# A DLRM tower on one core: other points for the Relus, the last tile's MLP, the picked fields and the transposes

## The diff under test

It alters six things. Three of the tiles pick 4 fields instead of 5 and gather the fifth, so that there are 440 gathers in 220 pairs instead of 437 in 219, and 72 picks instead of 75. Outside the last tile the slots are taken two at a time: both pairs are transposed in one run (and their copies stand first on VectorE and ScalarE), and the rest of both slots follows. The Relus stand ahead of the Gram and pick copies of their slot on ScalarE, and the third layer stands at slot 8 instead of 7. The last tile's Gram shares come one slot after their transposes instead of two. The last tile's first layer accumulates in other PSUM banks, ahead of the third layer of the tile before; each of its four blocks has a Relu and a signal of its own, and the second layer takes the blocks one by one. The last second-layer Relu is split between ScalarE and VectorE.

```diff
-PICKED = [0] + 15 * [5]
+PICKED = [0] + 3 * [5, 5, 5, 4] + 3 * [5]
-LAST_LAG = 2
+LAST_LAG = 1
 PICK_AT = {4: [6, 8, 9, 11], 5: [6, 8, 9, 11, 12]}
-LAYER3_AT = 7
+LAYER3_AT = 8
+    def turns():
+        together = (first_pair(LAST) + 1) // 2
+        return [(2 * m, 2 * m + 1) for m in range(together)] + [(q,) for q in range(2 * together, NQ)]
+        def last_layer1(b):
+            return tr_ps[:, b, 0, 0, :]
+        def last_layer2(b):
+            return pick_ps[:, 0, :] if b else mlp_ps[:, 0, :]
+        last_layer3_ps = gram_ps[:, 1, 0:P // NF, :].rearrange("p g j -> p (g j)")
# TensorE
+            def last_layer2_step(k):
+                if k == 0:
+                    pe.wait_ge(y_copied, LAST)
+                pe.wait_ge(last_h1_ready, k + 1)
+                low_half = nc.tensor.matmul(last_layer2(0), w2_sb[:, k, 0:P], h1[:, k, :],
+                                            start=(k == 0), stop=(k == KH - 1))
+                high_half = nc.tensor.matmul(last_layer2(1), w2_sb[:, k, P:H2], h1[:, k, :],
+                                             start=(k == 0), stop=(k == KH - 1))
...
-            for q in range(NQ):
-                transpose_pair(q)
-                t, i = place_of(q)
-                ... (shares, picks, layers of slot q)
+            for turn in turns():
+                for q in turn:
+                    transpose_pair(q)
+                for q in turn:
+                    t, i = place_of(q)
+                    ... (shares, picks, layers of slot q, as before)
             for due in shares_due(NQ):
                 multiply(*due)
             layer2(LAST - 1)
+            plain_layer1(LAST, 0)
             layer3(LAST - 1)
-            for b in range(KH):
-                plain_layer1(LAST, b)
-            layer2(LAST)
-            layer3(LAST)
+            for k in range(KH):
+                if k + 1 < KH:
+                    plain_layer1(LAST, k + 1)
+                last_layer2_step(k)
+            last_layer3()
# VectorE: the same turns, copy_pair first; at the end
             copy_y(LAST - 1)
+            last_relu2_high()
             copy_y(LAST)
# ScalarE
-            for q in range(NQ):
-                if q % 2 == 1:
-                    copy_pair(q)
-                t, i = place_of(q)
-                ... (copies of dots, parts of the tables, copies of picks)
-                if t >= 2 and i == max(LAYER1_AT) + 1:
-                    relu1(t - 2)
-                if t >= 2 and i == LAYER2_AT + 1:
-                    relu2(t - 2)
-                if t == LAST and i == PLAIN_LAYER1_AT[-1]:
-                    relu1(t - 1)
+            for turn in turns():
+                for q in turn:
+                    if q % 2 == 1:
+                        copy_pair(q)
+                for q in turn:
+                    t, i = place_of(q)
+                    if t >= 2 and i == max(LAYER1_AT) + 1:
+                        relu1(t - 2)
+                    if t >= 2 and i == LAYER2_AT + 1:
+                        relu2(t - 2)
+                    if t == LAST and i == PLAIN_LAYER1_AT[-1] + 1:
+                        relu1(t - 1)
+                    ... (copies of dots, parts of the tables, copies of picks)
...
             relu2(LAST - 1)
-            relu1(LAST)
-            relu2(LAST)
+            for b in range(KH):
+                last_relu1(b)
+            last_relu2_low()
```

More of the change, by code:

```diff
@@ L234, in dlrm_tower @@
         h2_ready = sem("h2_ready")
+        last_h1_ready = sem("last_h1_ready")
+        last_layer2_low_done = sem("last_layer2_low_done")
+        last_layer2_high_done = sem("last_layer2_high_done")
+        last_h2_low_ready = sem("last_h2_low_ready")
+        last_h2_high_ready = sem("last_h2_high_ready")
         layer3_done = sem("layer3_done")
@@ L423, in plain_layer1 @@
                     pe.wait_ge(last_loaded, 32)
-                    pe.wait_ge(y_copied, t)
+                    if t < LAST:
+                        pe.wait_ge(y_copied, t)
+                    else:
+                        pe.wait_ge(copied_even, (NQ + 1) // 2)
+                        pe.wait_ge(copied_odd, NQ // 2)
+                summed = mlp_ps[:, b, :] if t < LAST else last_layer1(b)
                 for j in range(NJP):
-                    last = nc.tensor.matmul(mlp_ps[:, b, :], w1_last_sb[:, j, b * P:(b + 1) * P], wide[:, t % 2, j, :],
+                    last = nc.tensor.matmul(summed, w1_last_sb[:, j, b * P:(b + 1) * P], wide[:, t % 2, j, :],
                                             start=(j == 0), stop=(j == NJP - 1))
@@ L443, in layer3 @@
                 last.then_inc(layer3_done, 1)
-            pe.wait_ge(ident_ready, 1)
-            for q in range(NQ):
-                transpose_pair(q)
-                t, i = place_of(q)
[L449 to L461, removed]
+            def last_layer2_step(k):
[6 more added lines that the diff above has]
+                                             start=(k == 0), stop=(k == KH - 1))
+                if k == KH - 1:
+                    low_half.then_inc(last_layer2_low_done, 1)
+                    high_half.then_inc(last_layer2_high_done, 1)
@@ new lines, in last_layer3 @@
+            def last_layer3():
+                pe.wait_ge(last_h2_low_ready, 1)
+                nc.tensor.matmul(last_layer3_ps, w3_sb[:, 0:1].to_broadcast([P, P]), h2[:, 0, :], start=True, stop=False)
+                pe.wait_ge(last_h2_high_ready, 1)
+                nc.tensor.matmul(last_layer3_ps, w3_sb[:, 1:2].to_broadcast([P, P]), h2[:, 1, :],
+                                 start=False, stop=True).then_inc(layer3_done, 1)
+            pe.wait_ge(ident_ready, 1)
+            for turn in turns():
[3 more added lines that the diff above has]
+                    t, i = place_of(q)
+                    for due in shares_due(q):
+                        multiply(*due)
+                    for u, f in picks_due(t, i):
+                        pick_rows(u, f)
+                    if t >= 2:
+                        for b in LAYER1_AT.get(i, []):
+                            layer1(t - 2, b)
+                        if i == LAYER2_AT:
+                            layer2(t - 2)
+                        if i == LAYER3_AT:
+                            layer3(t - 2)
+                    if t == LAST and i in PLAIN_LAYER1_AT:
+                        plain_layer1(t - 1, PLAIN_LAYER1_AT.index(i))
@@ L511, in copy_y, with last_relu2_high @@
                     dve.wait_ge(out_stored[t % 2], t // 2 * 16)
-                nc.vector.tensor_copy(y[:, t % 2, :], mlp_ps[0:1, 2, :]).then_inc(y_copied, 1)
+                summed = mlp_ps[0:1, 2, :] if t < LAST else last_layer3_ps[0:1, :]
+                nc.vector.tensor_copy(y[:, t % 2, :], summed).then_inc(y_copied, 1)
+            def last_relu2_high():
+                dve.wait_ge(last_layer2_high_done, 1)
+                nc.vector.tensor_scalar(h2[:, 1, :], last_layer2(1), b2_sb[:, 1:2], 0.0, ALU.add,
+                                        ALU.max).then_inc(last_h2_high_ready, 1)
             dve.wait_ge(base_loaded, 16)
@@ L522, in _ @@
             hots = 0
-            for q in range(NQ):
-                if q % 2 == 0:
-                    copy_pair(q)
-                t, i = place_of(q)
[L527 to L538, removed]
+            for turn in turns():
+                for q in turn:
+                    if q % 2 == 0:
+                        copy_pair(q)
+                for q in turn:
+                    t, i = place_of(q)
+                    for unit in units_done(q - 1):
+                        copy_dots(*unit, 0)
+                    for unit in units_done(q - 2):
+                        copy_dots(*unit, 1)
+                    if t == 0 and i in SPLIT_AT:
+                        split_table(2 * SPLIT_AT.index(i))
+                        split_table(2 * SPLIT_AT.index(i) + 1)
+                    while hots < len(pick_order) and pick_order[hots][0] <= q + HOT_LEAD:
+                        make_hot(hots)
+                        hots += 1
+                    if t >= 2 and i == LAYER3_AT + 1:
+                        copy_y(t - 2)
             for unit in units_done(NQ - 2):
@@ L588, in relu2, with last_relu1, last_relu2_low @@
                 last.then_inc(h2_ready, 1)
+            def last_relu1(b):
+                act.wait_ge(layer1_done, LAST * KH + b + 1)
+                nc.scalar.activation(h1[:, b, :], last_layer1(b), ACT.Relu, bias=b1_sb[:, b:b + 1]).then_inc(last_h1_ready, 1)
+            def last_relu2_low():
+                act.wait_ge(last_layer2_low_done, 1)
+                nc.scalar.activation(h2[:, 0, :], last_layer2(0), ACT.Relu, bias=b2_sb[:, 0:1]).then_inc(last_h2_low_ready, 1)
             act.dma_start(base[:, 0:STARTS[1]], table_base[:, 0:STARTS[1]]).then_inc(base_loaded, 16)
@@ L591, in _ @@
             act.dma_start(base[:, STARTS[1]:], table_base[:, STARTS[1]:]).then_inc(ids_loaded, 16)
-            for q in range(NQ):
-                if q % 2 == 1:
```

(23 more changed lines are left out.)

## The program it belongs to

```python
# B = 2048 samples, 32 fields, rows of 256 floats; all float32
e = jnp.stack([tbl_f[ids[:, f]] for f in range(32)], axis=1)      # (2048, 32, 256)
iu, ju = jnp.triu_indices(32, k=1)
z = jnp.einsum('bnd,bmd->bnm', e, e)[:, iu, ju]                   # (2048, 496)
h = jnp.concatenate([z, dense_ctx], axis=1)                       # (2048, 512)
h = jnp.maximum(h @ W_top1 + b_top1, 0.0)                         # 512 wide
h = jnp.maximum(h @ W_top2 + b_top2, 0.0)                         # 256 wide
y = h @ W_top3                                                    # (2048, 1)
```

## Where the time went without the edit

| what | value |
|---|---|
| median of 3 runs | 594.77 us |
| the profiled execution, its span | 597.83 us, 596.0 us |
| granted TensorE clock, mean | 0.983 |
| busy: TensorE matmul, weight load | 551.2 us (92%), 510.7 us (86%) |
| busy: GpSimd, VectorE, ScalarE | 417.5 us (70%), 314.8 us (53%), 275.1 us (46%) |
| chain of waits: TensorE, GpSimd, ScalarE, issue | 83%, 7%, 4%, 4% |
| busy in 305 to 340 us: TensorE, GpSimd | 34.33 and 26.46 of 35.00 us |
| granted clock, 560 to 570 and 570 to 596 us | 1.00, 0.87 |

### One profiled run, no edit

The page is one execution under the profiler, slowest core; times in us unless marked ns, Lnnn a source line. Parts: engine busy times, 40 slices in busy tenths (PEclk is TensorE's granted clock), DMA queues, the critical chain, the costliest instruction groups (busy, mean ns, idle before and its releaser), DMA issues.

```text
span 596.0 us, 30331 instructions
## 1 busy us (share of the span) xinstructions
PE 551.2 (92%) x13674; PEld 510.7 (86%) x13674; DVE 314.8 (53%) x1088; ACT 275.1 (46%) x641; POOL 417.5 (70%) x444
## 2 busy tenths in 40 slices
PE   2778799999999999999999999999999999999877
PEld 1767789898989989898998989899898989989777
DVE  2995645536465544646373564636535464552440
ACT  2675436254443625345362544536254453625551
POOL 6777777777777777777777777777777777767100
PEclk9997899999999999999999999999999999999988
DMA  6786433434344343434434343343434344337100
GB/s 182 239 286 196 122 108 108 122 109 124 110 111 121 108 122 107 121 108 116 117 109 124 109 123 108 112 121 106 122 109 124 103 117 115 109 104 248 41 4 0
DMA packets 27477, 72.18 MB, mean 121 GB/s; under 512 B 8574, under 2 KB 11562, under 8 KB 27092
## 3 DMA queue, kind: packets, MB, share of 16 engines
q0 software_dynamic: 20976, 57.31, 33.0%
q1 hardware_dynamic: 6084, 12.71, 7.2%
q10 hardware_dynamic: 288, 0.22, 0.2%
HBM read 69.49 MB, written 0.01 MB: 117 GB/s over the span
## 4 chain that ended last, share of the span: by engine, by line
PE 83%; POOL 7%; ACT 4%; issue 4%; DMA 1%; DVE 0%; ACTq 0%; DVEq 0%
PE pick_ps L400 33%; PE gram_ps L383 16%; PE tr_ps L362 14%; PE mlp_ps L415 11%; POOL emb L348 7%; PE mlp_ps L434 5%; PE mlp_ps L426 3%; PE mlp_ps L441 2%; ACT xt L568 1%; ACT h L587 1%; ACT h L581 1%; ACT wide L282 1%; DMA emb<-tables,rows 0%; ACT xt L257 0%; DMA ids<-idx 0%
## 5 line engine op out<-in xcount | busy, mean ns | idle before, releaser
L348 POOL DMA_INDIRECT emb<-tables,rows x437 | 416.7, 953 | 136.6 <-issue 127.3
L400 PE MATMUL pick_ps<-hot,parts 128*128 128x128 bf16 x3600 | 220.4, 222 | 2.9 <-DVE hot L494 2.9
L400 PEld LDWEIGHTS pick_ps<-hot,parts 128*128 128x128 bf16 x3600 | 207.6, 99 | 6.9 <-issue 3.6
L257 DVE COPY xt<-tr_ps 128x512 f32<-128x512 f32 (+1 forms) x129 | 82.7, 657 | 159.9 <-PE tr_ps L362 159.5
L494 DVE TENSOR_SCALAR hot<-want,row_of 128x128 bf16<-128x128 uint16 x600 | 106.8, 274 | 89.7 <-PE pick_ps L400 84.7
L362 PE MATMUL tr_ps<-ident,emb 128*128 128x128 f32 x874 | 129.9, 280 | 22.3 <-DMA emb<-tables,rows 12.4
L568 ACT COPY xt<-pick_ps 128x256 f32<-128x256 f32 x75 | 46.2, 616 | 186.4 <-PE pick_ps L400 175.7
L383 PEld LDWEIGHTS gram_ps<-xt 128*32 128x32 f32 x8192 | 93.7, 111 | 30.8 <-issue 24.7
L362 PEld LDWEIGHTS tr_ps<-ident,emb 128*128 128x128 f32 x874 | 97.7, 143 | 25.9 <-issue 24.5
L383 PE MATMUL gram_ps<-xt 128*32 128x32 f32 x8192 | 113.5, 201 | 4.1 <-issue 3.1
L257 ACT COPY xt<-tr_ps 128x512 f32<-128x512 f32 (+1 forms) x129 | 82.2, 662 | 74.4 <-PE tr_ps L362 74.1
(11 more groups left out here) (21 smaller groups left out, 124.3 us busy)
## 6 DMA issues: line engine op xcount, KB each, us to landing
emb<-tables,rows POOLq DMA_INDIRECT x437
stage<-picked SPq DMA_DIRECT2D x10, 512.0 KB, 4.2
want<-picked_ids SPq DMA_DIRECT2D x15, 160.0 KB
parts<-w_last SPq DMA_DIRECT2D x1, 2048.0 KB
w_sb<-w SPq DMA_DIRECT2D x1, 1280.0 KB
w_sb<-w SPq DMA_DIRECT2D x1, 512.0 KB
dots<-low SPq DMA_DIRECT2D x14, 30.0 KB
out<-y SPq DMA_DIRECT2D x16, 0.5 KB
```

The source lines that it names most:

```text
L257: return copy(here.rearrange("p h s (a f) -> p a h s f", f=nf), src)
L348: nc.gpsimd.indirect_dma_start(out=emb[:, g % RING, :], out_offset=None, in_=tables, in_offset=bass.IndirectOffsetOnAxis(ap=rows[:, g:g + ...
L400: last = nc.tensor.matmul(pick_ps[:, h, :], parts[:, i, f, v, h * P:(h + 1) * P], hot[:, n % 2, v, :], start=(v == 0 and i == 0), stop=(v ...
```

## Measured

Run time went down by 0.83%.

The changed kernel takes 589.75 us (median of 6 runs, 586.87 to 592.23) beside 594.33 us of the kernel before (6 runs). The ratio is 0.9917 with a 95% interval of 0.9891 to 0.9943: faster by 0.8%, a quarter of what was forecast. The profiled execution took 589.03 us, its span is 587.2 us.

The account below looks back on a forecast made before the run. TensorE was taken to bound the kernel, with GpSimd close behind. Terms of -8, about -5, -4 and -6.5 us gave -23.5; 4 us taken off for GpSimd left -19 us, so 575.5 us, range 568 to 586.

Parts of the forecast that it names:

- Picks: Tiles with four picked fields: three picks fewer save TensorE 8.8 us, six more transposes cost about 0.9, so -8 us.
- Paired transposes: Transposing two pairs in one run: half of 0.17 us saved over 100 turns, less new waits for pick copies, -4 us.
- new waits as a rival: Paired turns: TensorE waits 0.3 us per turn for pick copies and one-hots, +30 us, 601 us; slower by over 1%: 0.04.
- The third layer's waits: Third layer waiting for its Relu, 10.3 us, some 6 in the steady stretch: early Relus and slot 8 take about 5.
- The end: Tail: earlier Gram copies 3 us, first layer kept busy about 2, Relus block by block 1.5, in all -6.5 us.
- GpSimd's limit: Gathers: last one only a few us earlier, TensorE some 16 us behind it and waiting in places; 4 us off the gain.
- the steady terms of the forecast: Savings before the tail: picks -8 us, third layer's waits about -5, transposes of two pairs in one run -4.

## Afterwards

### Why the prediction was wrong

The forecast was 575.5 us with a range of 568 to 586; measured were 589.75 us, 4.6 us less than before (594.33 us) instead of 19. The direction was right, but the outcome fell within 1% of the time before, to which the forecast gave a chance of 0.06. Two steps failed: the paired transposes, put at -4 us, cost about 4 us, and the last tile's own length, put at no change, grew by 4.3 us and took back most of what the new end won.

What makes the kernel faster is the three picks that became gathers: with five picked fields in all tiles again and everything else kept, the time is 597.04 us, not faster than before (ratio 1.0019, 0.9984 to 1.0053). The rest of the change cancels: with five picks and each pair in a slot of its own, what is left (the early Relus, the third layer's slot, the new end) gave 592.48 us against 595.49 us of before, -3.0 us, and the paired turns on top of it cost 4.6 us (3.9 us by the ratios 1.0019 and 0.9954, as the two ran on different chips).

**Picks, forecast -8 us.** Right. Putting them back cost 7.3 us with paired turns, and 4.8 us with single ones (592.48 against 587.65 us). In the kernel of 587.65 us TensorE runs close behind the gathers: in 9 of the 11 tiles from the sixth on some transpose starts 3.1 to 3.8 us after its gather's start. That may be why less of the saving reaches the time there; the two kernels ran on different chips, too.

**Paired transposes, forecast -4 us.** This step failed in sign. The transposes' busy time did fall, by 9.0 us in the two kernels with five picks, but busy times of matmuls overlap: from the start of one instruction to the start of the next it was 3.3 us, while the Gram runs that now follow each other took 5.0 us more for the same work and the MLP's layers 2.8 us more. The price in time is about 4 us where TensorE bounds, and 2.1 us (intervals overlap) in the changed kernel. The forecast took half of a gain of 0.17 us a turn between two rows of durations; that half, 8.5 us over 100 turns before its discount for new waits, came true in the busy time and not in the time. It named new waits as a rival, but priced them at 30 us and put that aside. Nor did the cost lie where the rival had it, at pick copies and one-hots (the picks kept 56 ns a matmul in tiles 2 to 14), but largely in pauses inside the Gram runs that nothing in the profile releases.

**The third layer's waits, forecast -5 us.** Better than forecast ahead of the last tile: of the 10.3 us of waits 8.6 us lay there, and not 6, and all are gone. In the kernel with five picks and single turns the last tile starts 9.0 us earlier than before, though its profiled execution and that of before are 4.9 us further apart than the medians.

**The end, forecast -6.5 us.** The size was right where the forecast looked and wrong in sum. The stretch behind the last transpose shrank from 24.4 to 18.1 us, by 6.3 us. But the last tile ahead of it, at which the forecast did not look, grew from 29.7 to 34.0 us, and with five picks and single turns even to 37.6 us. With the whole old end put back the changed kernel took 590.61 us, 0.9 us more and not to be told from it: so little is the new end worth in time. The growth goes with the Gram shares that come one slot behind their transposes instead of two. They stand on copies that ScalarE makes behind a Relu and four other copies, and short waits there are followed by a lower clock: the five kernels with one slot take 34.0 to 38.2 us in the last tile at mean clocks of 0.87 to 0.95, the three with two slots 29.7 to 31.1 us at 1.00. With two slots put back alone the last tile took 30.6 us, what follows it 20.9 instead of 18.1 us, and the kernel 587.37 us. With one slot the third layer's result is also copied later, right ahead of tile 14's first layer, which needs the copy: in the kernel with five picks and single turns TensorE waited 2.57 us for it. Together the third layer's and the end's items brought 3.0 us, where the forecast had 11.5.

**GpSimd's limit, forecast as 4 us off the sum.** Too small. TensorE was 16 us behind the last gather, the forecast said, and so about as much could be won before the tail. But no transpose in any of these traces starts less than 3.0 us after its gather's start, and the last tile adds to the backlog by itself, 5.5 us even in the kernel with a third of the pick work left out. In that kernel, with 64 us less pick time, the backlog at the start of the last tile was 7.7 us, so that 14 of the 21.8 us of before were gone, and the three more gathers took 3 of these 14. That leaves 11 us, where the steady terms of the forecast summed to 17: at least 6 us had to go, not 4. The changed kernel did not get so far; it is 3.5 us behind that kernel, and behind the one with single turns, at the start of the last tile.

A small slip in the sum: 594.77 - 19 is 575.8 us, not 575.5.

On the rows of the gathers the Trainium skill says, in "Perfetto Trace Analysis", section "DMA Instruction — SWDGE (GPSIMD)", that the end of such a row is when the last descriptor has been generated and not when the data has moved. The traces agree: a row is 0.95 us long, and no transpose follows sooner than 3.0 us after its start.

What stays open: why the Gram runs pause more often in paired turns. It was seen (84 pauses against 70) and not taken apart. The early Relus and the third layer's slot were not run alone, so their share of the 3.0 us is read from traces, and why the last tile takes 37.6 us with five picks and a lag of one slot is only in part accounted for.

### What to carry to other kernels

Look at how far behind its supplier an engine is at each tile's start, not at the end, and subtract the least distance that ever occurs. More than that is not to be won, however much work is taken away, and it can be less: here it was 14 us of 21.8 - 3.0 = 18.8. A difference between two rows of busy time is not a saving for pipelined matmuls; compare the starts of what follows. When work at the end is moved earlier, add up the stretch that it moves into as well, above all copies that stand behind others on the engine that must release it.

### What the runs showed of the hardware

Waits of 1.13 and 1.92 us close together, and one of 2.66 us, were followed by a stretch at a lower clock. In the changed kernel TensorE waits 2.66 us ahead of a pair's transposes in the steady stretch (its timeline):

```profile
300.63 0.65 PE L382 MATMUL tr_ps<-ident,emb 128*128 128x128 f32 x4
303.94 1.09 PE L382 MATMUL tr_ps<-ident,emb 128*128 128x128 f32 x4 [2.66 <-issue]
304.96 1.17 PE L403 MATMUL gram_ps<-xt 128*32 128x32 f32 x64
306.06 3.78 PE L459 MATMUL mlp_ps<-h,w_sb 128*128 128x128 f32 x16
```

and the 16 instructions of the second layer then take 3.78 us instead of 2.05, at a granted clock of 0.50 from 306 to 310 us: the lower of the two levels, 1.2 of 2.4 GHz. "Issue" before these transposes probably hides a gather. The pair waits for two, started at 298.97 and 300.22 us; the chain of waits has the transfer of the first gather until 301.74 us and then 2.21 us of "issue", and the landing of the second is not in the trace. The Trainium skill, "TensorE: Matmul & The Clock Gate", section "Part 1: The HAM clock gate (the "warmup" mystery)", has the same two levels.

Pauses stand inside the runs of 32-column Gram matmuls in all kernels, with no releaser. Apart from them an instruction starts every 10 ns on average; the longest pause of a kernel is 1.2 to 2.2 us. The Trainium skill, "Runtime: NRT & Kernel Launch", section "Instruction fetch mechanics", says that fetching is hidden because dispatch is slower than the refill; no run here shows whether these pauses are fetches.
